# Causal mask of the two-head maxima moved from TensorE products into VectorE, for the second batch row

### What does this kernel compute?

```python
xn = _layernorm(x)
# attention, 16 heads of 16, T = 1024, D = 256
q, k, v = split(xn @ w_qkv.T + b_qkv); q, k = _rope(q, k)
scores = einsum('bhtd,bhsd->bhts', q, k) / sqrt(16)
scores = where(causal, scores, -inf)
probs = softmax(scores)
out = einsum('bhts,bhsd->bhtd', probs, v).reshape(b, t, d) @ w_out.T + b_out
# feed-forward: base product plus eight gated low-rank adapters
x = x + out + ffn(xn)
```

### What does the change do?

In quads 4 to 7, the MAX steps whose keys end on the diagonal and that hold one pair of heads (the steps with 384 or 512 keys: eight of a quad, 32 in all) get no mask products: four matmuls fewer for each, 128 of 384. VectorE then runs, for each of the step's two heads, a `tensor_tensor_reduce` that adds a row-mask tile to the scores in PSUM, writes the sum back there and reduces it to the maximum; before it was one `tensor_reduce` over both heads. The row-mask tile is made once by GpSimd at the start and takes 2 KB of a partition; the ring of exponential tiles has 9 places and not 10. The orders of all five engines and the bank table are new, for the whole kernel.

```diff
-PT_RING = 10
+PT_RING = 9
...
+ADDED = {(q, m) for q in range(QUADS, NQ) for m, (_i, _c, _key0, _w, _p) in enumerate(MAXES) if _key0 + _w == (_i + 1) * P and len(_p) == 1}
...
+        mask_rows = sb("mask_rows", [P, HALF])
...
-                diagonal = key0 + w == (i + 1) * P
+                diagonal = key0 + w == (i + 1) * P and (q, m) not in ADDED
...
                 if m == 0 and q > 0:
                     dve.wait_ge(*made("RM", 0, piece_of(q - 1, 1)))
+                if (q, m) in ADDED:
+                    dve.wait_ge(mask_rows_ready, 1)
+                    for a in range(2):
+                        scores = bank_of("MAX", q, m)[:, a, 0:w]
+                        last = nc.vector.tensor_tensor_reduce(scores, scores, mask_rows[:, HALF - w:], 1.0, -3e38, ALU.add, ALU.max,
+                                                              pmax[:, a, pairs[0], i, c:c + 1])
+                    last.then_inc(signal["dve", "MAX"], 1)
+                    return
                 src = bank_of("MAX", q, m)[:, :, 0:len(pairs) * w].rearrange("p a (n w) -> p a n w", w=w)
                 nc.vector.tensor_reduce(pmax[:, :, pairs[0]:pairs[-1] + 1, i, c], src, AX, ALU.max).then_inc(signal["dve", "MAX"], 1)
...
-            for tile_ in (warm, identf, sel_angles, identr, maskr, sel_values, sel_sums):
+            for tile_ in (warm, identf, sel_angles, identr, maskr, sel_values, sel_sums, mask_rows):
                 last = nc.gpsimd.memset(tile_[:], 0.0)
...
+            nc.gpsimd.affine_select(out=mask_rows[:, HALF - P:], in_=mask_rows[:, HALF - P:], compare_op=ALU.is_ge, fill=MASKED, base=0, pattern=[[-1, P]],
+                                    channel_multiplier=1).then_inc(mask_rows_ready, 1)
```

A piece of the order of TensorE in quad 5, before and after (E.q.r, MAX.q.m and PV.q.u are single steps):

```diff
-    MAX.5.3 E.3.16 MAX.5.4 PV.3.7 E.3.17 MAX.5.5 E.4.0 PV.3.8 MAX.5.6 PV.3.9 E.4.1 MAX.5.7 E.4.2 MAX.5.8-9 E.4.3 MAX.5.10 E.4.4-5 PV.4.0 MAX.5.11 E.4.6
+    MAX.5.2 PV.3.6 E.3.16-17 MAX.5.3-4 PV.3.7 MAX.5.5 E.4.0 PV.3.8 E.4.1 MAX.5.6 PV.3.9 MAX.5.7 E.4.2-3 MAX.5.8-10 E.4.4 PV.4.0 MAX.5.11 E.4.5 PV.4.1
```

More of the change, by code:

```diff
@@ L83 @@
     "pe": steps("""
[L84 to L95, removed]
@@ L96 @@
-    MAX.5.3 E.3.16 MAX.5.4 PV.3.7 E.3.17 MAX.5.5 E.4.0 PV.3.8 MAX.5.6 PV.3.9 E.4.1 MAX.5.7 E.4.2 MAX.5.8-9 E.4.3 MAX.5.10 E.4.4-5 PV.4.0 MAX.5.11 E.4.6
-    MAX.5.12 PV.4.1 E.4.7 PV.4.2 E.4.8 MAX.5.13 E.4.9 PV.4.3 MAX.5.14 E.4.10 PV.4.4 E.4.11 MAX.5.15 E.4.12 PV.4.5 E.4.13 MAX.5.16 PV.4.6 MAX.5.17
-    E.4.14 MAX.5.18 O.0.1 E.4.15 MAX.5.19 O.0.2 MT.0.6 O.0.0 E.4.16 MAX.6.0-1 E.4.17 MAX.6.2 PV.4.7 MAX.6.3 E.5.0 MAX.6.4 PV.4.8 MAX.6.5 E.5.1 MAX.6.6
-    O.0.3 MAX.6.7 E.5.2 PV.4.9 MAX.6.8 E.5.3 MAX.6.9 PV.5.0 MAX.6.10 E.5.4 MAX.6.11 PV.5.1 E.5.5 MAX.6.12 PV.5.2 E.5.6 MAX.6.13 E.5.7 MAX.6.14-15 E.5.8
@@ L100 @@
[L100 to L103, removed]
@@ L104 @@
-    PV.7.5 E.7.14 PV.7.6 E.7.15 SS.1.0 E.7.16-17 PV.7.7 SV.1.0 PV.7.8-9 O.1.2 SS.1.1 O.1.1 SV.1.1 O.1.0 LP.1.0
+    CS.0.0 CS.0.3 CS.0.1 T.0.1 CS.0.2 T.0.0 V.0.1 QK.0.0-1 T.0.3 V.0.0 T.0.2 V.0.3 V.0.2 QK.0.3-4 VB.0.0 QK.0.6 QK.0.2 QK.0.7 GT.0.0 QK.0.5 F.0.0 F.0.3
+    F.0.2 F.0.1 MAX.0.0-3 T.1.0-1 MAX.0.4-5 QK.1.0-1 MT.0.0 V.1.0 MAX.0.6-8 T.1.2-3 MAX.0.9-11 QK.1.3 MAX.0.12 E.0.0 QK.1.2 MAX.0.13 E.0.1 QK.1.5
+    MAX.0.14 E.0.2 MAX.0.15 QK.1.4 V.1.3 MAX.0.16-17 E.0.3 MAX.0.18-19 QK.1.6 MAX.1.0-2 MT.0.1 V.1.2 V.1.1 MAX.1.3 E.0.4 MAX.1.4 PV.0.0 E.0.5 MAX.1.5
@@ new lines @@
+    E.0.6 QK.1.7 E.0.7 MAX.1.6 E.0.8 PV.0.1-2 MAX.1.7 E.0.9 PV.0.3 MAX.1.8 E.0.10 MAX.1.9 PV.0.4 MAX.1.10 GT.1.0 MAX.1.11 F.1.0 MAX.1.12 E.0.11
+    MAX.1.13 F.1.1 MAX.1.14 E.0.12 MAX.1.15 PV.0.5 MAX.1.16 E.0.13 MAX.1.17 F.1.2 MAX.1.18 E.0.14 MAX.1.19 F.1.3 MT.0.2 MAX.2.0 E.0.15 MAX.2.1-2 PV.0.6
+    MAX.2.3 E.0.16 MAX.2.4 PV.0.7 E.0.17 MAX.2.5 E.1.0 PV.0.8 MAX.2.6 E.1.1 MAX.2.7 PV.0.9 E.1.2 MAX.2.8 E.1.3 MAX.2.9 PV.1.0 MAX.2.10 E.1.4 MAX.2.11
+    PV.1.1 E.1.5 MAX.2.12 PV.1.2 E.1.6 MAX.2.13 E.1.7 MAX.2.14-16 E.1.8 PV.1.3 E.1.9 MAX.2.17 PV.1.4 E.1.10 MAX.2.18-19 E.1.11 PV.1.5 MAX.3.0 E.1.12
@@ new lines @@
+    MAX.3.1 E.1.13 MAX.3.2 MT.0.3 E.1.14 MAX.3.3-4 E.1.15 PV.1.6 E.1.16 MAX.3.5 PV.1.7 MAX.3.6 E.1.17 MAX.3.7 PV.1.8 E.2.0 MAX.3.8 E.2.1 MAX.3.9 PV.1.9
+    E.2.2 MAX.3.10 E.2.3 MAX.3.11 E.2.4-5 MAX.3.12 PV.2.0 MAX.3.13 E.2.6 MAX.3.14 PV.2.1 E.2.7 MAX.3.15 PV.2.2 MAX.3.16 E.2.8 MAX.3.17 E.2.9 MAX.3.18
+    E.2.10 MAX.3.19 E.2.11 PV.2.3 MAX.4.0 E.2.12 MAX.4.1 PV.2.4 E.2.13 MAX.4.2 MT.0.4 PV.2.5 E.2.14 MAX.4.3 E.2.15 PV.2.6 MAX.4.4 E.2.16 MAX.4.5 PV.2.7
+    E.2.17 MAX.4.6 PV.2.8 E.3.0 MAX.4.7 PV.2.9 E.3.1 MAX.4.8 E.3.2 MAX.4.9 E.3.3 MAX.4.10 E.3.4 MAX.4.11-12 E.3.5-7 MAX.4.13-14 PV.3.0 MAX.4.15 E.3.8
@@ new lines @@
+    PV.3.1 E.3.9 MAX.4.16 E.3.10 PV.3.2 MAX.4.17 E.3.11 PV.3.3 MAX.4.18 E.3.12 MAX.4.19 PV.3.4 MAX.5.0 E.3.13 PV.3.5 E.3.14 MT.0.5 MAX.5.1 E.3.15
+    MAX.5.2 PV.3.6 E.3.16-17 MAX.5.3-4 PV.3.7 MAX.5.5 E.4.0 PV.3.8 E.4.1 MAX.5.6 PV.3.9 MAX.5.7 E.4.2-3 MAX.5.8-10 E.4.4 PV.4.0 MAX.5.11 E.4.5 PV.4.1
+    MAX.5.12 E.4.6 PV.4.2 MAX.5.13 E.4.7 MAX.5.14 PV.4.3 E.4.8 MAX.5.15 E.4.9 MAX.5.16 E.4.10 MAX.5.17 PV.4.4 E.4.11 MAX.5.18 E.4.12 PV.4.5 E.4.13
+    MAX.5.19 E.4.14 PV.4.6 MAX.6.0-1 E.4.15 MAX.6.2 O.0.3 MT.0.6 MAX.6.3 E.4.16 O.0.2 O.0.1 MAX.6.4 E.4.17 MAX.6.5 O.0.0 MAX.6.6 PV.4.7 MAX.6.7 E.5.0
@@ new lines @@
+    PV.4.8 MAX.6.8 E.5.1 MAX.6.9 PV.4.9 E.5.2 MAX.6.10 E.5.3 MAX.6.11-12 E.5.4 PV.5.0 E.5.5 MAX.6.13 PV.5.1 MAX.6.14 E.5.6 PV.5.2 MAX.6.15 E.5.7
+    MAX.6.16-17 E.5.8 PV.5.3 MAX.6.18 E.5.9 PV.5.4 MAX.6.19 E.5.10-11 MAX.7.0 E.5.12 MAX.7.1 E.5.13-14 MT.0.7 MAX.7.2 E.5.15 MAX.7.3 E.5.16 MAX.7.4
+    PV.5.5 MAX.7.5 E.5.17 PV.5.6 MAX.7.6 E.6.0 PV.5.7 MAX.7.7 E.6.1 MAX.7.8 PV.5.8 MAX.7.9 E.6.2 MAX.7.10 PV.5.9 E.6.3 MAX.7.11 E.6.4 MAX.7.12 E.6.5-6
+    MAX.7.13-14 E.6.7 PV.6.0 MAX.7.15 E.6.8 MAX.7.16 PV.6.1 E.6.9 MAX.7.17 PV.6.2 MAX.7.18 E.6.10 PV.6.3 E.6.11 MAX.7.19 PV.6.4 E.6.12-13 MT.0.8
@@ L105 @@
+    E.6.14-15 PV.6.5 E.6.16 PV.6.6 E.6.17 PV.6.7 E.7.0 PV.6.8-9 E.7.1-5 PV.7.0 E.7.6-7 PV.7.1 E.7.8 PV.7.2 E.7.9 PV.7.3 E.7.10-11 PV.7.4 E.7.12 PV.7.5
+    E.7.13 SS.1.0 E.7.14-15 PV.7.6 E.7.16-17 PV.7.7 SV.1.0 PV.7.8-9 O.1.2 SS.1.1 O.1.0 SV.1.1 O.1.1 LP.1.0
     """),
     "act": steps("""
-    T.0.0-1 CS.0.1 V.0.0 CS.0.0 CS.0.3 T.0.3 T.0.2 V.0.3 V.0.1 hi.0.0 V.0.2 CS.0.2 GE.0.0 GT.0.0 K0.0.0 hi.0.1-2 T.1.1 T.1.0 hi.0.3 K0.0.1 V.1.1 T.1.3
-    hi.1.0 T.1.2 E.0.0-1 V.1.0 hi.1.1 E.0.2 V.1.2 E.0.3-4 V.1.3 E.0.5-6 GE.1.0 E.0.7-9 hi.1.3 E.0.10-11 EV.0.0 E.0.12-13 GT.1.0 E.0.14-17 hi.1.2 E.1.0
@@ L109 @@
-    EV.0.1 E.1.1-6 EV.1.0 E.1.7-17 E.2.0-3 EV.1.1 E.2.4-9 EV.2.0 E.2.10-17 E.3.0-1 EV.2.1 E.3.2-6 EV.3.0 E.3.7-17 E.4.0 EV.3.1 E.4.1-9 EV.4.0 E.4.10-17
-    E.5.0-2 EV.4.1 E.5.3-5 EV.5.0 E.5.6-17 E.6.0-2 EV.5.1 E.6.3-8 EV.6.0 E.6.9-17 E.7.0 EV.6.1 E.7.1-13 EV.7.0 E.7.14-17 SV.1.0 EV.7.1 SV.1.1
+    CS.0.0 CS.0.3 T.0.1 CS.0.2 CS.0.1 T.0.0 T.0.3 T.0.2 V.0.1 hi.0.0 V.0.0 V.0.2-3 GE.0.0 GT.0.0 hi.0.1 K0.0.0 hi.0.3 T.1.0-1 K0.0.1 hi.0.2 V.1.0 T.1.3
+    T.1.2 E.0.0-2 hi.1.0 V.1.3 E.0.3 V.1.2 V.1.1 E.0.4-8 GE.1.0 EV.0.0 E.0.9 hi.1.2 E.0.10 GT.1.0 hi.1.1 E.0.11-17 E.1.0-1 EV.0.1 E.1.2-5 EV.1.0
@@ L111 @@
+    E.1.6-16 hi.1.3 E.1.17 E.2.0-1 EV.1.1 E.2.2-7 EV.2.0 E.2.8-17 E.3.0 EV.2.1 E.3.1-11 EV.3.0 E.3.12-17 E.4.0-1 EV.3.1 E.4.2-7 EV.4.0 E.4.8-17 E.5.0-1
+    EV.4.1 E.5.2-6 EV.5.0 E.5.7-17 E.6.0-2 EV.5.1 E.6.3-9 EV.6.0 E.6.10-17 E.7.0 EV.6.1 E.7.1-11 EV.7.0 E.7.12-17 SV.1.0 EV.7.1 SV.1.1
     """),
     "dve": steps("""
-    S.0.0-1 N.0.0-1 S.0.2-3 N.0.3 N.0.2 S.1.1 QK.0.1 QK.0.0 sum.0.0 S.1.3 lo.0.0 GL.0.0 GA.0.0 S.1.2 QK.0.3 QK.0.2 VB.0.0 QK.0.4-5 sum.0.1 S.1.0 lo.0.1
-    QK.0.7 F.0.2 QK.0.6 F.0.3 MAX.0.0-1 F.0.0-1 MAX.0.2-3 QK.1.0-1 MAX.0.4-5 RM.0.0 MAX.0.6-7 MT.0.0 MAX.0.8-14 QK.1.5 MAX.0.15 QK.1.2 MAX.0.16 QK.1.4
@@ L115 @@
[L115 to L118, removed]
+    S.0.1 S.0.0 N.0.1 N.0.0 S.0.3 S.0.2 N.0.2-3 QK.0.1 QK.0.0 S.1.2 sum.0.0 S.1.1 lo.0.0 QK.0.3 GL.0.0 VB.0.0 GA.0.0 S.1.0 QK.0.2 sum.0.1 QK.0.7 S.1.3
@@ new lines @@
+    QK.0.6 QK.0.4 lo.0.1 F.0.0 QK.0.5 F.0.2-3 F.0.1 MAX.0.0-5 RM.0.0 QK.1.0 MT.0.0 QK.1.1 MAX.0.6-11 QK.1.3 MAX.0.12-13 QK.1.2 MAX.0.14 QK.1.5 MAX.0.15
+    QK.1.4 MAX.0.16-19 RM.0.1 MAX.1.0-1 MT.0.1 MAX.1.2 QK.1.6 MAX.1.3-4 GL.1.0 MAX.1.5 QK.1.7 MAX.1.6-7 GA.1.0 MAX.1.8-11 F.1.0 MAX.1.12-13 F.1.1
+    MAX.1.14-17 F.1.2 MAX.1.18-19 RM.0.2 MT.0.2 MAX.2.0-4 F.1.3 MAX.2.5-17 RC.0.0 MAX.2.18-19 RM.0.3 MAX.3.0-2 MT.0.3 MAX.3.3-19 RC.1.0 RM.0.4
+    MAX.4.0-2 MT.0.4 MAX.4.3-17 RC.2.0 MAX.4.18-19 RM.0.5 MAX.5.0 MT.0.5 MAX.5.1-13 RC.3.0 MAX.5.14-19 RM.0.6 MAX.6.0-2 O.0.3 MAX.6.3 O.0.2 MT.0.6
@@ L119 @@
+    O.0.1 MAX.6.4-5 O.0.0 MAX.6.6-19 RM.0.7 MAX.7.0 RC.4.0 MAX.7.1 MT.0.7 MAX.7.2-19 RM.0.8 MT.0.8 RC.5.0 RC.6.0 SS.1.0 SL.1.0 SS.1.1 SL.1.1 O.1.0-1
+    LA.1.0
     """),
     "pool": steps("""
-    R.0.0-1 R.0.3 R.0.2 MB.0.0 BJ.0.0 R.1.3 R.1.1 B.0.3 B.0.2 B.0.0 N.1.1 R.1.0 N.1.0 sum.0.2 B.0.1 R.1.2 sum.0.3 N.1.3 lo.0.2 B.1.3 N.1.2 lo.0.3
-    sum.1.0 lo.1.0 sum.1.1 M.0.0-2 sum.1.3 sum.1.2 M.0.3 B.1.0 M.0.4 M.0.13 B.1.1-2 M.0.14 lo.1.1 M.0.15-17 M.1.0-3 lo.1.3 M.1.4 M.1.13-17 M.2.0-4
```

(21 more changed lines are left out.)

### Where does the old version spend its time?

How to read it: one execution, slowest core, us unless ns; L and a number is a source line. 1 busy time by engine, 2 the same in 40 slices (tenths; PEclk the granted TensorE clock), 3 DMA queues, 4 the chain that set the end, 5 groups by cost and what they waited for, 6 DMA issues and landing times.

```text
span 331.4 us, 6173 instructions; the slowest of 8 cores (322.7 to 331.4 us)
## 1 busy us (share of the span) xinstructions
PE 309.2 (93%) x2337; PEld 175.9 (53%) x2337; DVE 236.6 (71%) x319; ACT 173.2 (52%) x203; POOL 116.9 (35%) x173
## 2 busy tenths in 40 slices
PE   5999999868989899999999999997999999989995
PEld 4466586533563576745445545434765455432374
DVE  4347897879986978797899888865599998800023
ACT  1134013111448525377767777884247668889710
POOL 5202299970480512402430414413122033045600
PEclk9999999999999989999999999999899999999899
DMA  7900763743718005830670573429056011212005
GB/s 165 277 28 22 207 173 82 210 127 94 168 33 162 0 2 109 170 141 7 144 175 7 113 123 98 116 48 175 22 117 110 2 43 31 67 32 58 16 2 190
DMA packets 23113, 32.02 MB, mean 97 GB/s; under 512 B 7404, under 2 KB 13164, under 8 KB 23084
## 3 DMA queue, kind: packets, MB, share of 16 engines
q1 hardware_dynamic: 22572, 30.84, 38.7%
q10 hardware_dynamic: 512, 0.79, 1.1%
HBM read 18.57 MB, written 10.60 MB: 88 GB/s over the span
## 4 chain that ended last, share of the span: by engine, by line
PE 56%; issue 9%; SPq 8%; POOL 7%; ACT 6%; DVE 6%; DMA 6%; DVEq 0%; ACTq 0%; POOLq 0%
PE psum L728 17%; PE psum L706 10%; PE psum L676 10%; ACT pt L824 5%; DVE pmax L947 4%; PE psum L573 4%; PE psum L633 4%; PE psum L683 3%; PE psum L619 3%; DMA bo<-bo_in_dram 2%; DMA sc<-rsum_dram 2%; POOL xn L1063 2%; SPq L453 2%; SPq L484 1%; POOL rot L337 1%
## 5 line engine op out<-in xcount | busy, mean ns | idle before, releaser
L947 DVE TENSOR_REDUCE pmax<-psum 128x2 f32<-128x1024 f32 (+3 forms) x160 | 172.2, 1113 | 29.6 <-PE psum L683 15.9
L824 ACT ACTIVATE pt<-psum 128x1024 f32<-128x1024 f32 x144 | 142.9, 1034 | 78.3 <-PE psum L706 76.6
L728 PE MATMUL psum<-pt,v_aug 128*17 128x512 f32 (+3 forms) x768 | 77.6, 492 | 1.4 <-ACT pt L824 1.2
L676 PE MATMUL psum<-ks,qs 48*128 48x512 f32 (+3 forms) x384 | 69.3, 387 | 3.4 <-ACT pt L824 1.4
L706 PE MATMUL psum<-qs,ks 50*128 50x512 f32 (+3 forms) x384 | 67.4, 391 | 3.8 <-ACT pt L824 1.2
L1086 POOL TENSOR_SCALAR_AFFINE_SELECT pt<-pt 128x256 f32<-128x256 f32 (+1 forms) x48 | 23.0, 482 | 101.0 <-ACT pt L824 100.5
L706 PEld LDWEIGHTS psum<-qs,ks 50*128 50x128 f32 x384 | 33.5, 186 | 42.6 <-ACT pt L824 14.7
L676 PEld LDWEIGHTS psum<-ks,qs 48*128 48x128 f32 x384 | 34.4, 185 | 36.6 <-issue 11.9
L1081 POOL TENSOR_SCALAR_AFFINE_SELECT pt<-pt 128x256 f32<-128x256 f32 x64 | 24.5, 406 | 35.8 <-ACT pt L824 35.7
L683 PE MATMUL psum<-maskr,identr 64*128 64x128 f32 (+1 forms) x384 | 35.5, 261 | 0.0
L683 PEld LDWEIGHTS psum<-maskr,identr 64*128 64x128 f32 x384 | 34.1, 187 | 2.0
(11 more groups left out here) (88 smaller groups left out, 222.1 us busy)
## 6 DMA issues: line engine op xcount, KB each, us to landing
parts_dram<-rot SPq DMA_DIRECT2D x16, 512.0 KB, 4.4
ks<-parts_dram SPq DMA_DIRECT2D x14, 256.0 KB, 4.9
qs<-parts_dram SPq DMA_DIRECT2D x14, 256.0 KB, 7.0
ks<-parts_dram SPq DMA_DIRECT2D x18, 128.0 KB, 3.6
x<-x_in_dram SPq DMA_DIRECT2D x8, 256.0 KB, 5.9
out_dram<-x SPq DMA_DIRECT2D x8, 256.0 KB, 2.2
qs<-parts_dram SPq DMA_DIRECT2D x14, 128.0 KB, 5.8
oc<-oev SPq DMA_DIRECT2D x56, 32.0 KB, 2.1
```

Source lines behind the costliest of these rows:

```text
L676: last = nc.tensor.matmul(bank[:, a, n * w:(n + 1) * w], fr(qset[rows, p, i * P:(i + 1) * P]), fr(kset[rows, p, key0:key0 + w]), start=(n ...
L728: last = nc.tensor.matmul(values_of(q, half)[32 * h:32 * h + VC, f:HALF], v_aug[b][:, jj, g * QH + h, :], src[:, a, at:at + HALF - f], sta ...
L824: nc.scalar.activation(pt_of(q, r)[:], bank_of("E", q, r), ACT.Exp, scale=SCORE_SCALE).then_inc(signal["act", "E"], 1)
L947: nc.vector.tensor_reduce(pmax[:, :, pairs[0]:pairs[-1] + 1, i, c], src, AX, ALU.max).then_inc(signal["dve", "MAX"], 1)
```

### What were the times without the change?

| | before |
|---|---|
| measured time, median of 3 (us) | 330.88 (330.23 to 333.62) |
| profiled execution: its time / span of the slowest core (us) | 333.18 / 331.4 |
| busy in the span: PE, DVE, ACT, POOL (us) | 309.2, 236.6, 173.2, 116.9 |
| share of PE, DVE, ACT, POOL | 93%, 71%, 52%, 35% |
| mean granted TensorE clock, cores 0 to 7 | 0.979 to 0.995 |
| spans of the eight cores (us) | 322.7 to 331.4 |

### Did it help?

Change in run time: +2.3%.

| | before | after |
|---|---|---|
| measured time, median (us) | 330.77 (330.23 to 333.62, 4 runs) | 338.42 (337.1 to 342.13, 4 runs) |
| ratio, 95% interval | | 1.0231 [1.0128, 1.0335] |
| profiled execution: its time / span of the slowest core (us) | 333.18 / 331.4 | 342.13 / 340.3 |
| granted TensorE clock, cores | 0.979 to 0.995 | 0.955 to 0.973 |

The kernel became slower by 2.3% (interval 1.3 to 3.4%), about 7.6 us; 327.2 us was forecast.

The account below looks back on a forecast made before the run. TensorE was taken as the limit where the change acts; 330.9 - 5.8 for removed mask products + 2 for late banks gave about 327, stated as 327.2 us, range 322.5 to 332.5.

Parts of the forecast that it names:

- the new orders: Rewritten orders of the whole kernel: counted as zero, spread of a few us either way, the largest unknown.
- removed mask products: On TensorE in the 32 two-head diagonal steps: dropping four products a step gives back 5.8 us in all.
- late banks: Score banks freed later by VectorE, over 90% busy: TensorE waits more often and loses about 2 us.
- the 0.18 us that was read off one place: One diagonal step's mask products start at 206.07, the next group at 206.25: about 0.18 us back a step.
- TensorE at 96% busy: Between 176 and 289 us TensorE, busy 108.85 of 113 us, is the limit; time removed shortens the run nearly one for one.
- the preparation of the mask tile: On GpSimd, long before the tile's use; no cost was put in the sum.
- What VectorE pays: In the 32 steps: 0.15 to 0.28 us more a step, 5 to 9 us, none directly on TensorE's path.
- The way to a slower kernel that was named: Combined operation takes 1.0 us for 512 columns, VectorE needs 16 us more and limits the stage: about 335 us; slower 0.12.
- The ring of nine: Ring of exponential tiles with one place fewer: should cost little, as ScalarE is busy 77 of 113 us.

### Why was the prediction wrong?

**The main cause: the new orders, which the forecast counted as zero.** The forecast took 5.8 us off for removed mask products, added 2 us for late banks, and counted the rewritten orders as nothing. With the new tables of orders and banks alone, and the mask products left on TensorE, the kernel took 344.23 us (1.0365 of before, interval 1.0314 to 1.0416); with the addition on VectorE alone, in the old orders, 334.63 us (1.0063). The step that failed is the sentence that the orders count as zero, with a spread of a few us: what was set down as nothing cost nearly all of the 7.6 us, for with the new orders and neither mask products nor addition in the 32 steps the kernel still took 1.0225 of before. The diff showed them whole, and they could have been read against the trace.

**Most of it lies in the last part.** With only the order behind the last maxima put back, the new kernel took 1.0086 of the time before and not 1.0231, 4.8 us less; the new order of that part put alone into the old kernel made it 1.0146 of before, 4.8 us more. The new lines of VectorE and SyncE alone made it 1.0123 of before (4.1 us), those of TensorE and ScalarE alone 1.0047 (1.6 us). The trace shows how:

- VectorE inverts the sums of quad 5 behind the last maxima instead of ahead of them, and SyncE has transfers and an output store between the steps that bring the last sums to GpSimd. GpSimd's last scaling ends 24.7 us after the last row maxima and not 22.8 (medians of the cores). VectorE's and SyncE's lines were only changed together, so their shares stay open.
- GpSimd masks the last diagonal tiles behind that scaling, as before, and so later: TensorE waits for them, on one core 2.39 us, where it had waited 0.83 us for ScalarE. From 313 to 319 us, with the end of the wait and what came behind it, its granted clock was 0.77, a mixture of the two levels of 2.4 and 1.2 GHz, and two groups of products took 1.52 and 1.91 us instead of 1.07 and 1.04. From the scaling to the last addition it is 17.7 us and not 16.8. The page "TensorE: Matmul & The Clock Gate" of the Trainium skill, section "What's actually happening", says that the throttled state is the default and that activity releases it; the trace agrees, with 1.00 in the 4 us in which the wait began and 0.77 in the 6 us after them.
- Four output stores go to SyncE's queue immediately ahead of the final two, because the first of them waits for a late addition and one was put off from much earlier. From the last addition to the end it is 4.5 us and not 2.5. On every core the last store is issued 0.8 us behind the last addition, where before it was at once; from that issue to the end it takes 3.7 us and not 2.5 (medians).

By these medians the late sums are worth 1.9 us, the stretch with the wait and the lowered clock 0.9, and the stores 2.0.

**The rest goes with TensorE's clock in the stage of the changed steps.** The remaining 0.86% (2.9 us) lies there: with the new orders, the addition and the old last part the stage takes 112.4 us, and 109.4 before. But the three cores that kept the full clock took 109.4 to 109.8 us, and the five whose granted clock was 0.955 to 0.970 took 112.1 to 114.1. Before, six of eight cores kept it. At the full clock the new kernel's stage is thus as long as the old one's, and what it lost is clock. Why TensorE kept it less often is not shown: its matmuls are busy for 103.9 of 109.4 us where it was 106.5, so it rests more, but no run holds the clock fixed.

**What the removed products were worth: mis-sized, 5.8 us forecast.** With the mask of these 32 steps left out altogether, neither as products nor as an addition, and in the old orders, the kernel took 1.0017 of the time before (0.9978 to 1.0056), so the whole time gains between none and 0.7 us. Two things are in this. First, even at the full clock a step gave back less than the 0.18 us that was read off one place: quad 4 takes 25.5 us and not 26.3, quad 6 26.4 and not 26.9, quad 7 25.2 and not 25.5, each with eight changed steps, so 0.04 to 0.10 us a step (quad 5 varies by more than that from core to core). In the stage weight loads waited more: for VectorE 18.7 us and not 14.4, for ScalarE 16.4 and not 12.9 (medians of the cores). TensorE at 96% busy was not the only limit. Second, its clock fell: in quad 7 from 1.00 on all eight cores to 0.93 or 0.88 on seven, which then took 26.1 to 27.7 us for it, and over all compared executions and cores from 0.985 to 0.976. Taking these as 1.5% and 2.4% of full-rate work lost, that is an estimate of 2.8 us in 327. That waiting and clock together ate the 5.8 us is worked out from these figures and not tried by itself. The run also kept the preparation of the mask tile, which had been counted as free: TensorE's first products start 0.3 us later with it.

**What VectorE pays: somewhat less than forecast.** Forecast were 5 to 9 us more for the 32 steps; its busy time in the stage rose by 4.5, from 92.9 to 97.4 us, in the old orders. The combined operation takes 0.72 us for 512 columns, as the plain ones, and the accumulator read of 0.14 us lies inside the next operation. That late banks would cost TensorE about 2 us is neither confirmed nor refuted: against the run that leaves the mask out altogether, the addition made weight loads wait for VectorE for 20.9 us and not 18.7, and the kernel took 0.46% more, 1.5 us, within the noise. With the mechanism alone in the old orders the kernel ended at +2.1 us, since the products that it removed had given back next to nothing.

**The way to a slower kernel that was named.** It had VectorE as the new limit, with 1.0 us for a combined operation, and 335 us. The time came out near it, the reason did not: the operation took 0.72 us, and in the new orders the kernel without any addition or mask products in these steps took 1.0225, as much as with the addition (1.0231). Its own sum does not fit either: with 1.0 us an operation a pair takes 2.0 us against 1.22, some 25 us more for 32 steps; its 16 us is the distance to the plain pair.

**The ring of nine.** It was counted as nearly free. It was not tried alone; the new orders cost 3.65% with a ring of ten, so it is not needed to explain the loss.

**The new orders and the mechanism belong together.** In the old orders the mechanism costs 0.6%; in the new ones, 1.0231 with it against 1.0365 without, it gains 1.3%. The new stage order loses 8.0 us (117.4 against 109.4) when it must still hold the mask products, 4.4 us of it on the two cores that kept the full clock (113.8).

### What carries over to other kernels?

When a diff rewrites the order of the work, read the new order in the last stage first: what each queue issues ahead of the final stores, and what stands ahead of the last serial chain (here sums to SyncE, to GpSimd's scaling, to the masks, to TensorE). In this kernel nothing hid a delay there, and on several cores TensorE's wait brought a lowered clock with it. Then sort the cores of one execution by their granted clock: it shows whether a stage is longer by its order or by the clock. Work taken from an engine that is 96% busy is worth its time only if the waits on its neighbours' buffers do not take the place of it; leaving the work out altogether is the quick way to see the most that it can bring. To judge such a change, swap mechanism and order separately, as their effects do not simply add.
